# Channel norm with 128-column sums, a broadcast-column spread and transposes between projections

**Trace summary.** One profiled execution on the slowest core, in us unless ns is written; L12 is line 12 of the kernel. 1 busy time (PEld: TensorE's weight loads), 2 busy tenths in 40 slices (PEclk: granted clock), 3 DMA queues, 4 the chain that ended last, 5 costly groups with the idle time before them and its releaser, 6 DMA issues.

```text
span 1745.5 us, 17861 instructions
## 1 busy us (share of the span) xinstructions
PE 1427.3 (82%) x6652; PEld 797.3 (46%) x6652; DVE 1285.1 (74%) x1305; ACT 1070.7 (61%) x1863; POOL 1005.5 (58%) x761
## 2 busy tenths in 40 slices
PE   4516568799897998789897988889988999899698
PEld 2304435444553445444454545444454445454343
DVE  4975999994979667993979847994879978990000
ACT  3435435667566765667656675757667755675476
POOL 3682727546658556665666565676466645544544
PEclk7758778899898998999988998989989998899799
DMA  5100000000000100100001000010001000100000
GB/s 171 73 0 24 24 1 1 1 25 12 1 1 37 37 0 1 37 25 13 0 1 37 24 13 0 1 37 13 1 1 37 3 10 1 37 13 1 1 12 24
DMA packets 14245, 32.68 MB, mean 19 GB/s; under 512 B 2384, under 2 KB 5328, under 8 KB 13904
## 3 DMA queue, kind: packets, MB, share of 16 engines
q1 hardware_dynamic: 14160, 31.56, 5.2%
HBM read 23.17 MB, written 8.39 MB: 18 GB/s over the span
## 4 chain that ended last, share of the span: by engine, by line
PE 43%; POOL 26%; ACT 11%; DVE 11%; issue 8%; DMA 1%; POOLq 0%; SPq 0%; ACTq 0%; DVEq 0%
PE wbk L535 16%; PE acc L548 10%; DVE dacc L1108 8%; POOL dwo L926 8%; POOL gl L956 5%; PE wbk L628 5%; PE wbk L602 4%; POOL nrm L885 3%; PE wbk L637 2%; ACT hb L725 2%; ACT gh L724 2%; ACT hb L818 1%; PE wbk L587 1%; PE wbk L582 1%; POOL kt L906 1%
## 5 line engine op out<-in xcount | busy, mean ns | idle before, releaser
L1108 DVE SCALAR_TENSOR_TENSOR dacc<-qkvs,dww,dacc 128x930 f32<-128x930 f32 (+4 forms) x954 | 1053.2, 1187 | 0.0
L956 POOL TENSOR_TENSOR gl<-hb,gh 128x512 f16<-128x512 f32 x256 | 302.3, 1183 | 493.2 <-ACT hb L725 492.5
L818 ACT ACTIVATE hb<-wbk,b1s 128x512 f32<-128x512 f32 x256 | 175.4, 685 | 184.3 <-PE wbk L535 183.8
L926 POOL TENSOR_TENSOR dwo<-dwo,tapb 128x992 f32<-128x992 f32 (+1 forms) x104 | 241.7, 2324 | 15.1 <-ACT tapb L703 12.1
L548 PE MATMUL acc<-gh,w2h 128*128 128x512 f16 x512 | 202.3, 395 | 54.9 <-POOL gl L956 34.5
L1012 DVE RECIPROCAL den<-den 128x128 f32<-128x128 f32 x32 | 30.5, 952 | 269.6 <-ACT den L798 269.3
L548 PE MATMUL acc<-gl,w2h 128*128 128x512 f16 x512 | 201.8, 394 | 0.0
L548 PE MATMUL acc<-gh,w2l 128*128 128x512 f16 x512 | 201.6, 394 | 0.0
L724 ACT ACTIVATE gh<-hb,ewg 128x512 f16<-128x512 f32 x256 | 182.5, 713 | 3.0 <-DVE ewg L1061 3.0
L725 ACT ACTIVATE hb<-hb,ewg 128x512 f32<-128x512 f32 x256 | 182.0, 711 | 0.0
L535 PE MATMUL wbk<-th,w1h 128*128 128x512 f16 x512 | 163.8, 404 | 9.7 <-POOL tl L890 4.2
(11 more groups left out here) (147 smaller groups left out, 2319.7 us busy)
## 6 DMA issues: line engine op xcount, KB each, us to landing
xa<-x SPq DMA_DIRECT2D x8, 1024.0 KB, 5.1
yr<-x SPq DMA_DIRECT2D x8, 1024.0 KB, 5.0
out<-yr SPq DMA_DIRECT2D x16, 512.0 KB, 2.8
dwo<-w SPq DMA_DIRECT2D x1, 2048.0 KB, 11.1
yr<-w SPq DMA_DIRECT2D x2, 1024.0 KB, 16.0
dwo<-w_qkv SPq DMA_DIRECT2D x1, 768.0 KB, 4.9
wp<-w_proj SPq DMA_DIRECT2D x1, 512.0 KB, 12.1
pw<-w_pw SPq DMA_DIRECT2D x16, 24.0 KB
```

The costliest lines, as they stand in the source:

```text
L818: last = nc.scalar.activation(hb[:, f % GB, :], b[:], ACT.Gelu, bias=b1s[:, f % FT:f % FT + 1], scale=1.0 / (X_SCALE * W_SCALE))
L926: ins = nc.gpsimd.tensor_tensor(d3[:, oy, ox], d3[:, oy, ox], t3[:, iy, ix], ALU.add)
L956: nc.gpsimd.tensor_tensor(gl[:, f % GB, :], hb[:, f % GB, :], gh[:, f % GB, :], ALU.subtract).then_inc(g_low, 1)
L1108: ins = nc.vector.scalar_tensor_tensor(out=dst[:, oy, ox], in0=i3[:, jy, jx], scalar=dww[:, m, tap:tap + 1], in1=a3[:, oy, ox], op0=ALU.mu ...
```

**Starting point.**

| what | value |
|---|---|
| median of 3 runs | 1749.13 us (1745.73 to 1749.77) |
| the profiled execution's own time | 1747.45 us |
| its span | 1745.5 us |
| mean granted TensorE clock | 0.894 of full speed |
| TensorE matmul busy | 1427.3 us (82%) |
| VectorE busy | 1285.1 us (74%) |
| ScalarE busy | 1070.7 us (61%) |
| GpSimd busy | 1005.5 us (58%) |
| chain that ended last | PE 43%, POOL 26%, ACT 11%, DVE 11%, issue 8% |
| diagonal product L876 | 16 times, median 1.90 us |

**Computes.**

```python
x = x + conv_ref(ln_c(x))        # qkv 1x1, 5x5 depthwise, grouped 1x1, relu linear attention, proj, batch norm
t = to_tokens(x)                 # 1024 tokens of 256 channels
t = t + ffn_ref(ln_t(t))         # router, 6 experts of 341 hidden units, gelu, weighted sum
x = from_tokens(t, x)

def ln_c(v, eps=1e-6):           # ln_t is the same over channels, with eps 1e-5
    m = mean(v, axis=1); s = var(v, axis=1)
    return (v - m) / sqrt(s + eps)
```

**Modification.** The statistics are one item per norm. Each product of 128 positions with the mean weights now has 128 equal columns in place of one; it is written at an offset one column further than the last, so that column t keeps the mean of block t. The scale is spread by products whose stationary operand is one column of the scale broadcast to 128 columns and whose moving operand is a scaled identity; the diagonal product on GpSimd is gone. The schedule has empty groups around the statistics of the L = 0 norms (a fill follows each group), the token transposes stand between the projections, and four small tasks of VectorE stand later.

```diff
--- before.py
+++ after.py
@@ -48,6 +48,7 @@
 WB = 2
 GB = 4
 LAG = 3
+STEP = CH // 2
 
 X_SCALE, W_SCALE, G_SCALE = 256.0, 64.0, 16.0
 LN_C_EPS, LN_T_EPS, ATT_EPS, BN_EPS = 1e-6, 1e-5, 1e-15, 1e-5
@@ -133,15 +134,14 @@
     def norm_in(s):
 
         return [[("squares", s, 0, 0)], [("squares", s, 0, 1), ("sums", s, 0)],
-                [("stats", s, 0, 0)], [("stats", s, 0, 1), ("rnorm", s, 0)],
+                [], [("stats", s, 0), ("rnorm", s, 0)], [],
                 [("rbc", s, 0, 0), ("rbc", s, 0, 1)], [("apply", s, 0, 0)], [("apply", s, 0, 1)]]
 
     def norm_out(s):
 
         return [[("high", s, 0, 0)], [("low", s, 0, 0), ("high", s, 0, 1)], [("low", s, 0, 1)]]
 
-    give(("squares", 0, 0, 0), ("squares", 0, 0, 1), ("sums", 0, 0), ("weights", 0), ("stats", 0, 0, 0),
-         ("stats", 0, 0, 1), ("rnorm", 0, 0), ("rbc", 0, 0, 0), ("rbc", 0, 0, 1), ("apply", 0, 0, 0),
+    give(("squares", 0, 0, 0), ("squares", 0, 0, 1), ("sums", 0, 0), ("weights", 0), ("stats", 0, 0), ("rnorm", 0, 0), ("rbc", 0, 0, 0), ("rbc", 0, 0, 1), ("apply", 0, 0, 0),
          ("apply", 0, 0, 1), ("weights", 1), ("high", 0, 0, 0), ("low", 0, 0, 0), ("high", 0, 0, 1), ("low", 0, 0, 1))
     give(*[it for m in range(2, QT) for it in qkv(0, m)])
     add_base(0, 2)
@@ -170,34 +170,30 @@
                 for group in norm_in(1)[2:]:
                     give(*group, n=n)
         out = norm_out(nxt) if a else [[], [], []]
+        toks = [("tok", j, t) for t in range(TT)] if d else []
         if c:
             fill(2)
             give(*[("back", new, 1, ch, g) for ch in range(NCH) for g in range(2)])
             fill(1)
-            give(("proj", new, 0, 0), *out[0])
-            give(("proj", new, 0, 1))
-            give(("proj", new, 1, 0), *out[1])
-            give(("proj", new, 1, 1))
+            give(("proj", new, 0, 0), *out[0], *toks[:2])
+            give(("proj", new, 0, 1), *toks[2:4])
+            give(("proj", new, 1, 0), *out[1], *toks[4:6])
+            give(("proj", new, 1, 1), *toks[6:])
         else:
             give(*out[0], *out[1])
-        toks = [("tok", j, t) for t in range(TT)] if d else []
-        give(*toks[:2], n=n)
         if c:
-            if not d:
-                fill(2)
-            give(*out[2], ("squares", new, 1, 0))
-            give(*toks[2:4])
-            give(("squares", new, 1, 1), ("sums", new, 1))
-            give(*toks[4:])
+            give(*out[2])
+            fill(1 if d else 2)
+            give(("squares", new, 1, 0), ("squares", new, 1, 1), ("sums", new, 1))
         else:
-            give(*out[2], *toks[2:], n=n)
+            give(*out[2], *toks, n=n)
         if d:
             give(("relu_q", j, 0))
             give(("kv", j, 0, 0), ("kv", j, 0, 1), n=n)
             give(("mask", j, 0), ("relu_q", j, 1))
         if c:
             fill(1)
-            give(("stats", new, 1, 0), ("rnorm", new, 1))
+            give(("stats", new, 1), ("rnorm", new, 1))
             fill(1)
         if d:
             give(*[("att", j, 0, t) for t in range(4)], n=n)
@@ -416,7 +412,6 @@
         squared = [sem(f"squared{i}") for i in range(2)]
         summed = [sem(f"summed{i}") for i in range(2)]
         ln_chain = [sem(f"ln_chain{i}") for i in range(2)]
-        diag_made = [sem(f"diag_made{i}") for i in range(2)]
         normed = [sem(f"normed{i}") for i in range(2)]
         high_made = [sem(f"high_made{i}") for i in range(2)]
         low_made = [sem(f"low_made{i}") for i in range(2)]
@@ -629,18 +624,23 @@
                                                 (ac, qr)[k // CT][:, k % CT, c * CH:(c + 1) * CH],
                                                 start=(k == 0), stop=(k == 2 * CT - 1))
                 elif what == "stats":
-                    L, i = it[2:]
-                    for q in ((i,), (0, 1))[L]:
+                    L = it[2]
+                    for q in range(2):
                         pe.wait_ge(summed[L], s * 2 + (q + 1))
                         data = rb[:, :] if q == 0 else nrm[:, 0, :]
                         for t in range(TT):
-                            last = nc.tensor.matmul(b[:, q * TT + t:q * TT + t + 1], data[:, t * P:(t + 1) * P],
-                                                    mean_w[:, 0:1], start=True, stop=True)
+
+                            last = nc.tensor.matmul(b[:, q * STEP + t:q * STEP + t + P], data[:, t * P:(t + 1) * P],
+                                                    mean_w[:], start=True, stop=True)
                 elif what == "rbc":
                     L, c = it[2:]
                     if c == 0:
-                        pe.wait_ge(diag_made[L], s + 1)
-                    last = nc.tensor.matmul(b[:], spread[:], rb[:, c * CH:(c + 1) * CH], start=True, stop=True)
+                        pe.wait_ge(ln_chain[L], s * 4 + 4)
+                    for t in range(c * (CH // P), (c + 1) * (CH // P)):
+
+                        o = (t - c * (CH // P)) * P
+                        last = nc.tensor.matmul(b[:, o:o + P], sv[L][:, 3, t:t + 1].to_broadcast([P, P]), spread[:],
+                                                start=True, stop=True)
                 elif what == "logits":
                     pe.wait_ge(high_made[1], s * 2 + 2)
                     for k in range(CT):
@@ -803,11 +803,8 @@
                     sum_b_free(it, it[3])
                     last = nc.scalar.activation(sum_b[:, it[3], :], b[:], ACT.Identity, bias=pbias[:, it[3]:it[3] + 1])
                 elif what == "stats":
-                    L, i = it[2:]
-                    if L == 0:
-                        last = nc.scalar.activation(st[0][:, i, :], b[:, i * TT:(i + 1) * TT], ACT.Copy)
-                    else:
-                        last = nc.scalar.activation(st[1][:].rearrange("p a b -> p (a b)"), b[:, 0:2 * TT], ACT.Copy)
+                    bt = b[:].rearrange("p (q n) -> p q n", n=STEP)
+                    last = nc.scalar.activation(st[it[2]][:], bt[:, :, 0:TT], ACT.Copy)
                 elif what == "rbc":
                     L, c = it[2:]
                     last = nc.scalar.activation(rb[:, c * CH:(c + 1) * CH], b[:], ACT.Copy)
@@ -841,7 +838,9 @@
                                               pattern=[[-DIM, HG], [0, w]], channel_multiplier=1))
                 after(nc.gpsimd.affine_select(out=tile, in_=tile, compare_op=ALU.is_ge, fill=0.0, base=DIM - 1,
                                               pattern=[[DIM, HG], [0, w]], channel_multiplier=-1))
-            after(nc.gpsimd.memset(spread[:], X_SCALE))
+            after(nc.gpsimd.memset(spread[:], 0.0))
+            after(nc.gpsimd.affine_select(out=spread[:], in_=spread[:], compare_op=ALU.not_equal, fill=X_SCALE, base=0,
+                                          pattern=[[-1, P]], channel_multiplier=1))
             after(nc.gpsimd.memset(mhalf[:], -0.5))
             after(nc.gpsimd.memset(lg[:], -3.0e38))
             after(nc.gpsimd.memset(vt[:, :, :, P:P + 2], 1.0))
@@ -861,7 +860,7 @@
 
             def norm_scale(s, L):
 
-                pool.wait_ge(bank_drained, drained(("stats", s, L, 1 - L)))
+                pool.wait_ge(bank_drained, drained(("stats", s, L)))
                 m, q = st[L][:, 0, :], st[L][:, 1, :]
                 nc.gpsimd.tensor_tensor(sv[L][:, 0, :], m, m, ALU.mult).then_inc(ln_chain[L], 1)
                 pool.wait_ge(ln_chain[L], s * 4 + 1)
@@ -872,11 +871,6 @@
                                         ).then_inc(ln_chain[L], 1)
                 pool.wait_ge(ln_chain[L], s * 4 + 3)
                 nc.gpsimd.tensor_tensor(sv[L][:, 3, :], sv[L][:, 2, :], mhalf[:], ALU.pow).then_inc(ln_chain[L], 1)
-                pool.wait_ge(ln_chain[L], s * 4 + 4)
-                nc.gpsimd.tensor_tensor(rb[:].rearrange("p (t n) -> p t n", n=P),
-                                        ident[:].unsqueeze(1).to_broadcast([P, TT, P]),
-                                        sv[L][:, 3, :].unsqueeze(2).to_broadcast([P, TT, P]),
-                                        ALU.mult).then_inc(diag_made[L], 1)
 
             def norm_apply(s, L, m):
                 src = (xa, yrs[s % 2])[L]
@@ -1070,8 +1064,8 @@
                     ew_task(s, s % 2)
 
 
-            OF_LAST = {10: ("rden", 1, 0), 14: ("rden", 1, 1), 72: ("max",), 80: ("route",)}
-            OF_THIS = {58: ("rden", 0, 0), 64: ("rden", 0, 1)}
+            OF_LAST = {16: ("rden", 1, 0), 21: ("rden", 1, 1), 76: ("max",), 84: ("route",)}
+            OF_THIS = {62: ("rden", 0, 0), 68: ("rden", 0, 1)}
 
             for s in range(B + 1):
                 if s == B:
```

**Effect.** The edit saved 4.7% of the run time.

The kernel takes 1666.07 us (median of 4 runs, 1662.65 to 1668.31) where the kernel before takes 1749.45 us: ratio 0.9526, 95% interval 0.9504 to 0.9547, or 83 us less.

What follows compares the result with a forecast made beforehand. TensorE was taken as the bound: 8 us of waits plus 4 us of lower clock per image, over about six and a half images, gave 80 us; about 50 remained after gl waits. Forecast 1699 us, 8 in 10 between 1664 and 1735.

Steps and rivals of the forecast that it cites:

- TensorE sets the pace, interrupted by three waits: Where the change acts TensorE bounds; waits for diagonal product, channel sums and transpose drains total 10 us per image.
- The three waits would give 8 us of idle time per image: Spread's and transposes' waits vanish, the sums' wait halves: 41 us in five images, 8 per image.
- The lower clock would give back 4 us per image: Behind the three waits TensorE loses 5 us per image at the lower clock; 4 of these come back.
- The added columns cost nothing: In the sums, 128-column product pairs take 0.22 us, as much as one-column pairs, both held by the weight load.
- Over a third of the gain would come back as waits of TensorE for gl: GpSimd is loaded in the same stretch, so waits for gl take over a third; about 50 us remain.
- The first 240 us are held by VectorE and give nothing: At the start of the run VectorE sets the pace for 240 us, so no gain there.

**Why the prediction was right on the side and the range, and where it missed.**

The main cause of the outcome is the order of the work. With the whole new order and none of the new products the kernel took 1681.18 us, 67 of the 83 us less. In the five images of the middle the order does all of it: 935.4 us with the order alone, 937.1 with the whole change, 1006.2 before. What the new products add lies outside of these images, most of it in the launch up to the first routing exponential: the four kernels with the diagonal product on GpSimd took 316.0 to 321.4 us up to there, the five without it 307.7 to 315.3. The largest part of the order is that of the L = 0 norm ahead of qkv: the first half of its sums and its spread stand one feed-forward tile later, and its statistics are one item in place of two. With that alone put back the kernel took 1703.94 us, 38 us more than the changed one. With the transposes and the squares of the other norm put back it was 17 us more, with the diagonal product alone put back 17 us more, with one-column sums 6 us more, and with VectorE's old places no different (1665.28 us). Most of the gain is the clock of TensorE, not idle time: in one image of the middle its busy time fell from 175.4 to 165.5 us at the same amount of large products, with the granted clock up from 0.92 to 0.98, and its idle time only from 26.0 to 22.3 us.

- **TensorE sets the pace, interrupted by three waits**, for the sums, the scale and the drains of the transposes. Right for the images: VectorE was busy for the same 159 us of an image before and after, while the image went from 201.4 to 187.8 us. Each of the three waits was followed by the lower clock, as the prediction had it. (The rows that it calls 16 sum products are 16 records, which is 8 products; its microseconds are right.)
- **The three waits would give 8 us of idle time per image.** Too large. The wait for the sums was to halve and fell by a third, from 4.1 to 2.7 us (1.5 and 1.2). The wait for the scale was to vanish and went from 4.3 to 3.2 us, because GpSimd does two taps of the depthwise convolution (2.3 us each) and the low half of a feed-forward tile's hidden values (gl, 1.2 us) between the statistics and the norm's small steps, and these take another 2.6 us: 8 us in a row, against two feed-forward tiles of 2.6 us on TensorE. The drains of the transposes went from 3.3 to 0, but 1.7 us before the projections and 1.1 us more before the transposes came in their place. Idle time fell by 3.6 us in all.
- **The lower clock would give back 4 us per image.** Too small: the busy time fell by 10 us. I had counted the stretches right behind the three waits, and had left out the feed-forward products that follow them, the products of keys and values behind the transposes (5.92 us before, 3.73 after), and a fall behind no wait at all. Over the 5 us windows of an image, the clock that was not granted was worth 15 us of full speed before and 3.4 after.
- **The added columns cost nothing.** Right, and for the reason given: 8 such products take 1.78 us from start to start, where 8 one-column ones took 1.70, and the weight loads of 8 products fill 1.97 us with either width. But that is only half of it: with 128 columns alone the kernel before took 1733.50 us, 14 us less. In the norm behind the projections 16 one-column products in a row (32 records), with no wait ahead, were followed by a clock of 0.54 of full speed over the next 5 us; with 128 columns it stayed at 1.00. Over all traces the clock fell there in 15 of 18 such norms with one column and in none of 36 with 128. The prediction had nothing of this, as it read only the rows with waits.
- **Over a third of the gain would come back as waits of TensorE for gl**, the part of the feed-forward that GpSimd makes. This is the step that failed most: 30 us were taken off a sum of 80. Those waits did not grow, they fell from 34.5 to 28.8 us over the run. GpSimd was busy for 5.4 us less per image (123.8 to 118.4), 3.8 of them the two diagonal products. With nothing given back, 80 us stand against a measured 83, but as a sum of an idle term twice too large and a clock term less than half of what it was: that these two errors nearly cancel is luck. So is it that the measured 1666.07 us lies in the stated range, 2 us above its lower end; the forecast itself, 1699 us, had the gain at 50 us.
- **The first 240 us are held by VectorE and give nothing.** Wrong: the sixth application of a scale on GpSimd began at 202.2 us before and had begun by 192.3 after, so that nearly 10 us were won by then. TensorE's waits for the scale fell there from 35.2 to 27.2 us, the longest from 24.0 to 18.1. So the chain of the norm paces that stretch too, and not VectorE alone. With the order alone these waits were 31.4 us and the launch up to the first routing exponential took 321.4 us, against 316.0 before and 307.7 with the whole change: there the order gave nothing, and the new products did.

The two levels of the clock are those that "TensorE: Matmul & The Clock Gate" of the Trainium skill describes in its Part 1 (The HAM clock gate): 1.2 or 2.4 GHz, set by how busy the engine has lately been. Products of one kind took 1.06 us at the one level and 0.59 at the other here, and behind waits of 3 to 5 us the trace agrees. For the one-column sums the word "busy" is not that of the profile, which shows TensorE busy for all of the 5 us before the clock fell; there the measurement decides.

What stays open is why the clock falls at some short waits in one kernel and not at the same ones in another. With the old norm order it fell in three more places of the image, in parts whose order that edit does not touch. A part of the 38 us is that, and these runs don't divide it. The fill before the sums, the one before the spread and the merging of the statistics into one item were not undone apart, and the transposes not apart from the squares. Nor do the runs say what holds an image at its length: with the change, with one-column sums and with VectorE's old places alike the third to fifth images took 187.6 to 187.8 us, though TensorE was busy for 165.5, 169.7 and 166.9 us of one. So the 6 us of the one-column sums and the few us of other small edits are no measure of what such an edit is worth elsewhere.

**What to carry to other kernels.**

When TensorE is the pace, price a wait as its length plus the stretch at half clock behind it (not every wait has one: behind a wait of 2.9 us the changed kernel stayed at full clock), and look in the clock row for falls that have no wait ahead. A link of a slow side chain (GpSimd here) is cheapest hidden by moving independent TensorE work in front of the product that needs it: that, with the statistics merged into one item, was worth 38 us, where taking a 1.9 us step out of the chain was worth 17. Look at the launch apart from the images behind it: putting that step back cost 12 us in the launch and 9 in five images. Parts that fill the same wait don't add up: measure the whole order apart from the whole set of new products, and not only one edit at a time.

**What the runs showed of the hardware that was not expected.**

- Sixteen one-column fp32 products in a row (32 records), each with its own 128x128 weight load, were followed by half clock (feed-forward products of 1.01 to 1.06 us in place of 0.59) though TensorE never stood idle, in 15 of 18 norms; the same products with 128 columns were not in any of 36. The columns alone took the kernel before from 1747.47 to 1733.50 us.
- 128 columns in place of one cost 0.01 us per fp32 product (1.78 for 1.70 us per 8), so nearly all of the added work hid under what the one-column product already took.
- A spread by 8 products whose stationary operand is one column broadcast to 128 took 1.95 us; 2 products of 512 columns with a full stationary operand took 1.88 us.
- A slower stretch ahead of a wait can be free: with one-column sums TensorE was busy for 4.2 us more in an image, and the image took the same 187.8 us; the wait of 3.2 us and the fall behind it were gone.
